# Every sixth tile gathered by TensorE, and edge counts made one column per tile

### What is the reference?

```python
h = relu(layernorm(x))
hW = einsum('nd,tdf->tnf', h, W_edge) + b_edge[:, None, :]
msg = hW[etypes, src]
seg = dst * T + etypes
counts = segment_sum(ones, seg, num_segments=N * T)
msg = msg / counts[seg][:, None]
agg = segment_sum(msg, dst, num_segments=N)
hN = einsum('nd,tdf->tnf', h, W_node) + b_node[:, None, :]
out = x + relu(hN[ntypes, arange(N)] + agg)
```

### What does the change do?

TensorE gathers every sixth tile (126 of them). The count of a tile is one column of `p_count`: the one-hot, padded with zeros to 128 columns, is the stationary operand and a column of ones is streamed. At the end of a group of 32 tiles ScalarE copies these columns, one matmul with an identity turns them into rows, and ScalarE copies those to `counts_T`. Sources of a group of gathered tiles come by three DMAs in place of one; the picks of a group are spread over 18 tiles in place of 21, a tile's 25 gather matmuls over 5 in place of 6.

```diff
-PE_EVERY = 7
-PE_TILES = 112
+PE_EVERY = 6
+PE_OF = 1
+PE_TILES = 132
...
-    G_TILES = min(PE_TILES, ((NT - 16) // PE_EVERY) // PICK_GROUP * PICK_GROUP)
+    G_TILES = min(PE_TILES, ((NT - 16) * PE_OF // PE_EVERY) // PICK_GROUP * PICK_GROUP)
...
+    PE_AT = [(PE_EVERY * i + PE_OF - 1) // PE_OF for i in range(G_TILES + PICK_GROUP)]
...
-        onehot = sb("onehot", [P, ONEHOTS, WIN], BF16)
+        onehot = sb("onehot", [P, ONEHOTS, P], BF16)
...
+            def columns_out(c):
                 act.wait_ge(s_tile, end_of_group(c))
                 if c >= 1:
+                    act.wait_ge(s_colsT, c)
+                q = row_of_group(c) + first_of_group(c) - (COUNT_OFF + STEP * c)
+                n = end_of_group(c) - first_of_group(c)
+                nc.scalar.activation(cols[:, q:q + n], p_count[:, q:q + n], ACT.Copy).then_inc(s_cols, 1)
+
+            def counts_out(c):
+
+                act.wait_ge(s_colsT, c + 1)
+                if c:
                     act.wait_ge(s_cnt, c)
-                q = row_of_group(c)
-                nc.scalar.activation(counts_T[q:q + STEP], p_count[q:q + STEP, 0:WIN], ACT.Copy).then_inc(s_ct, 1)
+                frm = p_count if c == LAST else p_odd
+                nc.scalar.activation(counts_T[:], frm[:, 2 * P:2 * P + WIN], ACT.Copy).then_inc(s_ct, 1)
...
-                    for j in range(2 * s, min(2 * s + 2, NJ)):
+                    for j in range(3 * s, min(3 * s + 3, NJ)):
                         pick(1, j)
-                    g, r = divmod(s + PERIOD + PE_EVERY + 1, PERIOD)
-                    if 2 <= g < G_GROUPS:
-                        for j in range(r * NJ // PERIOD, (r + 1) * NJ // PERIOD):
-                            pick(g, j)
+
+                    for g in range(2, G_GROUPS):
+                        a, b = PE_AT[PICK_GROUP * (g - 1)] - 8, PE_AT[PICK_GROUP * g] - 8
+                        if a <= s < b:
+                            for j in range((s - a) * NJ // (b - a), (s - a + 1) * NJ // (b - a)):
+                                pick(g, j)
...
-                    pe.wait_ge(s_ct, c + 1)
-                nc.tensor.matmul(p_count[:, 0:WIN], lhsT=one_col[:, P - 1 - u:2 * P - 1 - u], rhs=onehot[:, t % ONEHOTS],
-                                 start=t == first_of_group(c), stop=t == end_of_group(c) - 1).then_inc(s_tile, 1)
+                    pe.wait_ge(s_cols, c + 1)
+                nc.tensor.matmul(p_count[:, u:u + 1], lhsT=onehot[:, t % ONEHOTS], rhs=ones[:, 0:1],
+                                 start=True, stop=True).then_inc(s_tile, 1)
+
+            def columns_turned(c):
+
+                pe.wait_ge(s_cols, c + 2)
+                if c != LAST:
+                    pe.wait_ge(s_part, T * c + 1)
+                to = p_count if c == LAST else p_odd
+                nc.tensor.matmul(to[:, 2 * P:2 * P + WIN], lhsT=cols[:], rhs=ident_b[:, 0:WIN], start=True, stop=True).then_inc(s_colsT, 1)
...
-                    i, r = divmod(s + PE_EVERY + 1, PE_EVERY)
-                    if 1 <= i < G_TILES and r >= 1:
-                        for j in range((r - 1) * NJ // 6, r * NJ // 6):
-                            gather(i, j)
+                    for i in range(1, G_TILES):
+                        a, b = PE_AT[i - 1], PE_AT[i] - 1
+                        if a <= s < b:
+                            for j in range((s - a) * NJ // (b - a), (s - a + 1) * NJ // (b - a)):
+                                gather(i, j)
```

More of the change, by code:

```diff
@@ L57, in gnn_program @@
     STEP = P // PACE
-    G_TILES = min(PE_TILES, ((NT - 16) // PE_EVERY) // PICK_GROUP * PICK_GROUP)
+    G_TILES = min(PE_TILES, ((NT - 16) * PE_OF // PE_EVERY) // PICK_GROUP * PICK_GROUP)
     G_GROUPS = G_TILES // PICK_GROUP
-    PERIOD = PICK_GROUP * PE_EVERY
     BW = SPAN * T
@@ L69, in gnn_program @@
     table = nc.dram_tensor("h_table", (N, 3 * D), BF16, kind="Internal").ap()
+    PE_AT = [(PE_EVERY * i + PE_OF - 1) // PE_OF for i in range(G_TILES + PICK_GROUP)]
     def by_pe(t):
-        return t % PE_EVERY == 0 and t // PE_EVERY < G_TILES
+        return t in PE_AT[:G_TILES]
     def pool_tiles_before(t):
-        return t - min(-(-t // PE_EVERY), G_TILES)
+        return t - len([s for s in PE_AT[:G_TILES] if s < t])
     POOL_TILES = [t for t in range(NT) if not by_pe(t)]
@@ L178, in gnn_program @@
         ones = sb("ones", [P, P], BF16)
-        one_col = sb("one_col", [P, 2 * P - 1], BF16)
+        ident_b = sb("ident_b", [P, P], BF16)
+        cols = sb("cols", [P, P], BF16)
         one_f = sb("one_f", [P, 1], F32)
@@ L300, in gnn_program @@
         s_rows = sem("s_rows")
+        s_cols = sem("s_cols")
+        s_colsT = sem("s_colsT")
         s_ct = sem("s_ct")
@@ L422, in _ @@
                            allow_small_or_imprecise_dtypes=True).then_inc(s_const, 1)
-            nc.gpsimd.memset(one_col[:], 0.0)
+            nc.gpsimd.memset(ident_b[:], 1.0)
+            nc.gpsimd.memset(onehot[:, :, WIN:P], 0.0)
             nc.gpsimd.iota(iota_w[:], [[1, WIN]], base=0, channel_multiplier=0,
@@ L430, in _ @@
             pool.wait_ge(s_const, N_CONST - 3)
-            nc.gpsimd.memset(one_col[:, P - 1:P], 1.0).then_inc(s_const, 1)
+            nc.gpsimd.affine_select(out=ident_b[:], in_=ident_b[:], compare_op=ALU.is_equal, fill=0.0, base=0,
+                                    pattern=[[-1, P]], channel_multiplier=1).then_inc(s_const, 1)
             nc.gpsimd.memset(ones[:], 1.0).then_inc(s_const, 1)
@@ L495, in load_sources @@
             def load_sources(g):
[L496 to L500, removed]
+                for q in range(PICK_GROUP):
+                    lo = PE_AT[g * PICK_GROUP + q] * P
+                    assert lo + P <= E
+                    view = bass.AP(src.tensor, src.offset + lo, [[0, P], [1, P]])
+                    act.dma_start(src_b[:, g % 2, q * P:(q + 1) * P], view).then_inc(s_srcb[g % 2], 16)
             def sources_to_half(g):
-                act.wait_ge(s_srcb[g % 2], 16 * (g // 2 + 1))
+                act.wait_ge(s_srcb[g % 2], 16 * PICK_GROUP * (g // 2 + 1))
                 if g >= 2:
@@ L590, in rows_out @@
                 if i >= ROWS_PE:
-                    act.wait_ge(s_tile, PE_EVERY * (i - ROWS_PE) + 1)
+                    act.wait_ge(s_tile, PE_AT[i - ROWS_PE] + 1)
                 nc.scalar.activation(rows_pe[:, i % ROWS_PE], p_rows.rearrange("p (k d) -> p k d", k=3), ACT.Copy).then_inc(s_rows, 1)
-            def counts_out(c):
+            def columns_out(c):
                 act.wait_ge(s_tile, end_of_group(c))
                 if c >= 1:
+                    act.wait_ge(s_colsT, c)
[5 more added lines that the diff above has]
+                if c:
                     act.wait_ge(s_cnt, c)
-                q = row_of_group(c)
-                nc.scalar.activation(counts_T[q:q + STEP], p_count[q:q + STEP, 0:WIN], ACT.Copy).then_inc(s_ct, 1)
+                frm = p_count if c == LAST else p_odd
+                nc.scalar.activation(counts_T[:], frm[:, 2 * P:2 * P + WIN], ACT.Copy).then_inc(s_ct, 1)
             def base_out(b):
@@ L611, in _ @@
                         if end_of_group(c) == s:
[L612 to L615, removed]
+                            columns_out(c)
+                            if c == LAST:
+                                counts_out(c)
+                    b, r = divmod(s - (COUNT_OFF + STEP + 2), STEP)
+                    if r == 0 and 0 <= b < LAST - 1:
+                        counts_out(b)
+                    if s == STEP * (LAST - 1) + DONE + 1:
+                        counts_out(LAST - 1)
+                    if by_pe(s + 2):
+                        rows_out(PE_AT.index(s + 2))
                     for k in range(NBK):
@@ L621, in _ @@
                             clear_bank(k)
[L622 to L628, removed]
+                    for g in range(2, G_GROUPS):
+                        if PE_AT[PICK_GROUP * (g - 1)] - 10 == s:
+                            sources_to_half(g)
+                    for g in range(2, G_GROUPS):
+                        if max(PE_AT[PICK_GROUP * (g - 1)] - 18, 0) == s:
+                            act.wait_ge(s_srch, g - 1)
+                            load_sources(g)
                     b, r = divmod(s - 47, STEP)
@@ L667, in _ @@
             nc.vector.memset(bias_l[:], 0.0)
-            nc.vector.memset(counts_T[:], 0.0)
+            nc.vector.memset(cols[:], 0.0)
             nc.vector.memset(cnt_sb[:], 0.0)
@@ L762, in make_onehot @@
                     dve.wait_ge(s_tile, t - ONEHOTS + 1)
-                nc.vector.tensor_scalar(onehot[:, t % ONEHOTS], iota_w[:], rel_T[:, t:t + 1], None,
+                nc.vector.tensor_scalar(onehot[:, t % ONEHOTS, 0:WIN], iota_w[:], rel_T[:, t:t + 1], None,
                                         ALU.is_equal).then_inc(s_onehot, 1)
@@ L887, in part_of_block @@
                 if b == LAST - 1:
-                    if u == DONE + 1:
+                    if u == DONE + 2:
                         count_use(b)
```

(30 more changed lines are left out.)

### What does the profiler show before the change?

The page is one execution under the profiler, slowest core; times in us unless marked ns, Lnnn a source line. Parts: engine busy times, 40 slices in busy tenths (PEclk is TensorE's granted clock), DMA queues, the critical chain, the costliest instruction groups (busy, mean ns, idle before and its releaser), DMA issues.

```text
span 903.3 us, 22612 instructions
## 1 busy us (share of the span) xinstructions
PE 820.0 (91%) x7337; PEld 624.4 (69%) x7337; DVE 681.3 (75%) x2760; ACT 234.1 (26%) x485; POOL 654.6 (72%) x698
## 2 busy tenths in 40 slices
PE   0599999999999999899999999999999999999886
PEld 0356777777777677677777777677776777777665
DVE  6786878778778778688688687787787787786445
ACT  3412232222222222222222222222222222222210
POOL 2577777777777777777777777777777777777771
PEclk9999999999999999999999999999999999999959
DMA  8433333333333333333333333333333333332331
GB/s 266 140 90 87 88 90 91 88 93 91 91 90 93 91 88 90 89 92 92 88 92 91 89 92 88 92 92 89 92 91 88 92 90 89 92 89 80 83 83 32
DMA packets 62131, 84.86 MB, mean 94 GB/s; under 512 B 13217, under 2 KB 50594, under 8 KB 61890
## 3 DMA queue, kind: packets, MB, share of 16 engines
q0 software_dynamic: 32352, 66.30, 27.7%
q1 hardware_dynamic: 15266, 9.99, 3.8%
q10 hardware_dynamic: 14400, 7.08, 2.9%
HBM read 79.32 MB, written 4.00 MB: 92 GB/s over the span
## 4 chain that ended last, share of the span: by engine, by line
PE 76%; DVE 9%; issue 5%; POOL 5%; ACT 3%; DMA 2%; DVEq 0%; POOLq 0%; SPq 0%; ACTq 0%
PE p_gather L1057 43%; PE acc L1041 14%; POOL rows L458 5%; PE p_even L1114 5%; PE p_odd L1114 4%; PE p_even L1070 4%; PE p_count L1048 3%; DVE picks L772 3%; DVE onehot L763 1%; DMA rows<-h_table,src_T 1%; ACT rows_pe L592 1%; ACT sums L577 1%; DVE part L852 1%; DMA x_sb<-in_x 1%; PE p_even L1092 1%
## 5 line engine op out<-in xcount | busy, mean ns | idle before, releaser
L458 POOL DMA_INDIRECT rows<-h_table,src_T x674 | 642.4, 953 | 211.8 <-issue 196.5
L1057 PE MATMUL p_gather<-h,picks 128*128 128x384 bf16 x2700 | 551.4, 328 | 0.0
L772 DVE TENSOR_SCALAR picks<-src_h,pick_id 128x384 bf16<-128x384 f16 x900 | 349.9, 404 | 12.9 <-PE p_gather L1057 12.6
L1057 PEld LDWEIGHTS p_gather<-h,picks 128*128 128x128 bf16 x2700 | 245.0, 102 | 93.6 <-DVE picks L772 2.2
L1041 PE MATMUL acc<-onehot,rows 128*128 128x112 bf16 x2022 | 233.3, 231 | 10.6 <-DMA rows<-h_table,src_T 8.0
L763 DVE TENSOR_SCALAR onehot<-iota_w,rel_T 128x112 bf16<-128x112 bf16 x782 | 206.3, 267 | 1.1 <-DVE rel_T L754 0.7
L1048 PE MATMUL p_count<-onehot,one_col 128*128 128x112 bf16 x782 | 168.2, 215 | 1.4 <-ACT counts_T L599 1.4
L1041 PEld LDWEIGHTS acc<-onehot,rows 128*128 128x128 bf16 x2022 | 137.4, 101 | 42.4 <-issue 23.9
L592 ACT ACTIVATE rows_pe<-p_gather 128x384 bf16<-128x384 f32 x108 | 52.9, 490 | 331.3 <-PE p_gather L1057 331.3
L783 DVE TENSOR_TENSOR sums<-sums,acc 128x112 f32<-128x112 f32 x124 | 33.5, 270 | 137.5 <-ACT sums L577 124.0
L577 ACT ACTIVATE sums<-acc 128x400 f32<-128x400 f32 (+3 forms) x125 | 62.3, 498 | 205.9 <-PE p_count L1048 205.9
(11 more groups left out here) (126 smaller groups left out, 314.3 us busy)
## 6 DMA issues: line engine op xcount, KB each, us to landing
rows<-h_table,src_T POOLq DMA_INDIRECT x674
src_b<-in_src ACTq DMA_DIRECT2D x36, 192.0 KB
nty_row<-in_node_type SPq DMA_DIRECT2D x1, 1562.5 KB
out<-outb SPq DMA_DIRECT2D x24, 64.0 KB
h_table<-h SPq DMA_DIRECT2D x2, 672.0 KB
x_sb<-in_x SPq DMA_DIRECT2D x2, 448.0 KB, 6.7
h_table<-h SPq DMA_DIRECT2D x1, 576.0 KB
w_n<-in_L_gnn_W_node SPq DMA_DIRECT2D x1, 512.0 KB
```

The costliest lines, as they stand in the source:

```text
L458: return nc.gpsimd.indirect_dma_start(rows[:, slot].rearrange("p k d -> p (k d)"), None, table, bass.IndirectOffsetOnAxis(ap=idx, axis=0))
L772: nc.vector.tensor_scalar(picks[:, g % 2, j].rearrange("p (q e) -> p q e", q=PICK_GROUP), src_h[:, g % 2, :, 0:P], pick_id[:, j:j + 1], No ...
L1057: last = nc.tensor.matmul(p_rows, lhsT=picks[:, g % 2, j, q * P:(q + 1) * P], rhs=h3[:, j].rearrange("p k d -> p (k d)"), start=j == 0, st ...
```

### How fast was the old version?

| What | Value |
|---|---|
| Median of three runs | 905.99 us |
| Profiled execution, its own time | 905.05 us |
| Its span | 903.3 us |
| TensorE busy (PE) | 820.0 us, 91% |
| Weight loads (PEld) | 624.4 us, 69% |
| VectorE busy (DVE) | 681.3 us, 75% |
| GpSimd busy (POOL) | 654.6 us, 72% |
| ScalarE busy (ACT) | 234.1 us, 26% |

### Faster or slower?

Run time went up by 6.8%.

The changed kernel takes 966.99 us (median, 965.75 to 968.59), the kernel before 905.29 us in the same comparison: ratio 1.0682, 95% interval [1.0663, 1.07]. The forecast was 938 us with a range of 915 to 965. The direction held, the time lies above the range.

The account below looks back on a forecast made before the run. The prediction took TensorE to set the pace after the change, in place of GpSimd: +60 us load, -32 us filled idle time, +9 us new waits, +37 in all. It named 938 us, range 915 to 965.

Parts of the forecast that it names:

- GpSimd's relief: On GpSimd: 18 indirect gathers fewer at 1.25 us each, 22.5 us taken from an engine that then no longer sets the pace.
- TensorE's load grows by about 60 us: On TensorE: more gather matmuls, less the saving on counts, plus turned columns, give a net load of +60 us.
- +75 for the gather matmuls: On TensorE: 18 more gathered tiles of 25 matmuls, 450 at 0.167 us each, add about 75 us.
- -16 for the counts: On TensorE: one-column count matmuls in place of the old ones save some 9 to 16 us over 782 tiles.
- +1 for turning the columns: On TensorE: turning the count columns into rows gives back about 1 us.
- 32 us of visible idle time on TensorE could be filled: TensorE's steady 800 us: about 8 us idle in 200, so 32 us could take added work.
- only 9 us of new waits: TensorE's wait for ScalarE's copy of each gathered tile, 0.50 us, stays and comes 18 times more, 9 us.
- VectorE has room for six more groups: VectorE makes six more groups of picks, 25 x 0.4 us each, and has room for them.
- The forecast's own sum was +37: Whole kernel: +60 - 32 + 9 = +37 us if every other wait vanishes, with GpSimd left waiting for free row slots.
- The way to the other side: TensorE has far more room than 32 us, the shorter GpSimd queue shows, about 890 us; faster by over 0.2%: chance 0.09.

### Why the direction was right and the time too low

**The main cause: TensorE got 450 more gather matmuls while it had little free time, and GpSimd's relief could not show.** With every sixth tile gathered and the old count the kernel took 967.9 us, as much as the whole change (967.0). With all 126 tiles still gathered but 21 matmuls for each in place of 25, it took 894.4 us: 504 matmuls less, 72.6 us less. Before the change GpSimd issued its 674 indirect gathers 1.25 us apart almost without a break and set the pace. In the changed kernel it waits 104 us for TensorE to free row slots.

**The forecast that TensorE's load grows by about 60 us was right.** It set +75 for the gather matmuls against -16 for the counts and +1 for turning the columns. The starts in the trace after give 0.163 us a matmul, 73.4 in all, -16.4 for the counts, 57 net. The Trainium skill, page TensorE: Matmul & The Clock Gate, section "Wait — 56ns, not 53.3ns?", states that matmul starts when warm lie the column count over 2.4 GHz plus about 2.5 ns apart, and never closer than about 25 ns. For 384 columns that gives an estimate of 162.5 ns, and the trace agrees with 163 ns at a granted clock of 0.99 to 1.00, its higher level; the one-column count took 28 ns.

**That a saved count matmul is worth something only where TensorE sets the pace was not said, and the runs show it.** With the count columns alone, at every seventh tile, the kernel took 905.9 us against 905.5: of the 16 us, 11 became longer waits ahead of ordinary tiles and 3 ahead of gathered ones, by the spacing of starts. With every sixth tile they were worth 10.3 us (967.9 to 957.6) where the picks start later and 8.3 us (975.3 to 967.0) where they start earlier. The trace suggests where part of the rest stays: two count matmuls stand between a tile's last gather matmul and the gathered tile, and in 72 of the 126 tiles that one starts within 0.3 us of the end of ScalarE's copy, so a shorter count shortens nothing there. No run isolates that share.

**The step that failed: that 32 us of visible idle time on TensorE could be filled, with only 9 us of new waits against it.** The forecast took idle time in the busy rows for room (8 us in the one stretch of 200 that it read; the four from 40 to 840 us hold 37) and netted 23 us. In the run with the sixth tile and the old count the stretch from the first gather to the last matmul grew by 61.6 us under 73.4 us of added matmuls, so only about 12 us were absorbed. Part of TensorE's waiting is hidden under the modelled ends of matmuls, so the spacing of starts shows it better: each step from one matmul's start to the next, less the median step of its kind, summed by what comes next, in us:

| TensorE waits ahead of | before | every sixth tile, old count | changed kernel |
|---|---|---|---|
| ordinary tiles (rows from GpSimd) | 19.3 | 2.3 | 2.5 |
| gathered tiles (rows over ScalarE) | 30.8 | 43.5 | 44.2 |
| products | 25.0 | 23.0 | 34.0 |
| all matmuls | 98.1 | 86.6 | 105.6 |

What vanished was mostly the wait for GpSimd's rows, 17 us. Most of the rest belongs to chains between engines, which more matmuls do not fill. One is the hand-over, from the last gather matmul over ScalarE's copy to the gathered tile. The forecast charged 0.50 us for each of 18 more, from the one row with that wait; it was 0.29 us a tile on average before and 0.35 after, so the total grew by 13 us where 9 were forecast: the charge for a new one was too large, and the growth at all the others was left out. Ending each gather a tile earlier took the idle time for the copy on the profile from 20.7 down to 3.1 us, and still the kernel got slower, 982.0 us: the waits ahead of gathered tiles fell from 44.2 to 26.7 us, those ahead of products rose from 34.0 to 53.1. Why that edit cost 15 us is open.

**A term that the forecast put at nothing: the order of the picks.** It said that VectorE has room for six more groups. It has room in busy time, but the change also puts a group's first pick in the same tile slot as the last matmul of the gather whose buffer it overwrites; at every seventh tile it stood one slot later. VectorE then waits 61 us there in place of 13, and TensorE waits for VectorE at products (34.0 us by the spacing of starts, 25.0 before). Starting the picks one tile later brought the changed kernel from 967.0 to 957.6 us, VectorE's wait to 22 us and the waits ahead of products to 24.2; starting them one tile earlier, with the old count, brought 967.9 to 975.3 us and the waits ahead of products from 23.0 to 33.5. The Trainium skill, page TensorE: Matmul & The Clock Gate, section "Architectural detail: the array is 16× 32×32, not 1× 128×128", calls ScalarE and VectorE strict FIFO; the trace fits that: a pick that had waited 1.09 us started at 420.02 us, the sum behind it only at 420.55, though its product had started at 418.50, and TensorE's next product waited 0.60 us for that sum.

**In sum:** +73 by the gather matmuls, -12 by waits that vanished, about -10 by the columns and +9 by the earlier picks make 60 of the measured 62 us. The forecast's own sum was +37, which gives 943 us; the 938 it named is 5 us lower, with no reason given. Against that sum the waits that did not vanish account for 11 us, the picks for 9 and the columns for 5. That the old count with later picks and the new count with earlier picks take the same time is a coincidence of the last two terms. The way to the other side, that TensorE had far more room than it showed and the time would come out near 890 us, did not happen: that time appeared only when 504 matmuls were left out.

### What carries over to other kernels?

When work moves between two engines that are both nearly full, price it on the receiver by the spacing of instruction starts, and count as room only the waits for the engine that is being relieved: here 17 us of 98, as the other waits, ahead of hand-overs and products, stayed or grew. Reducing an engine's load shows only where that engine sets the pace: the same cheaper count was worth nothing at every seventh tile and 8 to 10 us at every sixth. When a period is shortened, look again at fixed distances in the schedule: a reuse that was one slot after its release may now be in the same slot, and an engine that works in order hands that wait on.

### What did the runs show of the hardware that was not expected?

A matmul with a 128 x 128 stationary operand of its own takes 0.028 us from start to start with one column, no less than the 0.026 us (median) of those with 16 columns, where 112 columns take 0.049 us. The way from TensorE over ScalarE and back is long: from the last gather matmul's start to the copy's start 0.36 us, the copy 0.49 us, and at best another 0.24 us to the first matmul that uses it, about 1.1 us in all. The first two parts are steady over the 126 gathered tiles of the changed kernel (0.36 to 0.43 and 0.49 us); the third is 0.24 us in the median but up to 2.2 us, where TensorE comes to it later than the copy allows.
